# Expert layers on routed rows only: slots in DRAM, 23 tiles of 128 slots per layer, results scattered home

## What was changed

Each expert gets a region of 1,024 slots in a DRAM tensor `xs`. The router ranks each row within each of its two experts, and 16 indirect DMAs of GpSimd write the normalised row, its destination and its weight to its two slots. From the counts VectorE works out which expert and which slots each of 23 tiles covers; 23 tiles of 128 slots hold any routing of 1,024 rows to two of 8 experts. Per tile: load 128 slots, transpose, round and cut the input, the up product with the rows standing still and the expert's weights streaming, activation, transpose of the hidden units, the down product, weighting, and an indirect DMA that writes the rows home to a DRAM tensor `ys`. After 23 tiles `ys` is read back and the two results of a row are added to it. The cut weights of all 8 experts of a layer lie in one buffer, and are rounded by ScalarE and cut by GpSimd between the steps of attention. The loops of attention, which ran as hardware loops, are written out.

```diff
+NT = E + (2 * N - E) // P
+REGION = N
+XR = 5
+YR = 4
...
         @block.sync
+                sp.wait_ge(s["scattered"], 16 * 2 * T * (l + 1))
+                sp.wait_ge(s["map_ready"], l + 1)
+                for j in range(NT):
+                    r = j % XR
+                    if l or j >= XR:
+                        sp.wait_ge(s["yo_ready"], l * NT + (j - XR + 1 if j >= XR else 0))
+                    at = sp.value_load(row_i[0:1, j:j + 1], min_val=0, max_val=E * REGION)
+                    sp.dma_start(xt[r][:, :], xs[bass.ds(at, P), :]).then_inc(tile_loaded[r], 16)
+                for r in range(YR):
+                    sp.wait_ge(y_sent[r], 16 * used(YR, l + 1, r))
+                sp.dma_start(yb[:, :, :, :].rearrange("p t k d -> p (t k d)"),
+                             ys.rearrange("(p n) d -> p (n d)", p=P)).then_inc(s["yb_loaded"], 16)
...
         @block.gpsimd
+                for t in range(1 if l == 2 else 2, T):
                     if l == 2:
+                        context(t)
                     else:
+                        mask_keys(t)
+                    cut_low(l, t - 2) if l != 2 else cut_low(l, t - 1)
...
+                for t in range(T):
+                    for k in range(2):
+                        pool.indirect_dma_start(
+                            xs, bass.IndirectOffsetOnAxis(slot_i[:, 2 * t + k:2 * t + k + 1], 0), XM[:, t, k, :], None
+                        ).then_inc(s["scattered"], 16)
+                for j in range(NT):
+                    r = j % YR
+                    pool.wait_ge(s["yo_ready"], l * NT + j + 1)
+                    pool.indirect_dma_start(
+                        ys, bass.IndirectOffsetOnAxis(dest_i[:, j:j + 1], 0), yo[r][:, :], None,
+                        bounds_check=2 * N - 1, oob_is_err=False).then_inc(y_sent[r], 16)
...
         @block.tensor
+                def turn_input(j):
+                    r = j % XR
+                    pe.wait_ge(tile_loaded[r], 16 * (used(XR, l, j) + 1))
+                    if later(l, j - 1):
+                        pe.wait_ge(s["x_split"], n0 + max(0, j - 1))
+                    pe.transpose(psX[:, j % 2, :], xt[r][:, 0:D], c("ident")).then_inc(s["xT_done"], 1)
+
+                def up(j):
...
+                    where[j] = pe.value_load(expert_i[0:1, j:j + 1], min_val=0, max_val=E - 1)
+                    pe.wait_ge(s["x_split"], n0 + j + 1)
+                    n = UPW[l] // parts
+                    for b in range(parts):
...
+                        pe.matmul(o, xhi[j % 3][:, :], weights(j, 0, *cols), start=True, stop=False, ...)
+                        pe.matmul(o, xhi[j % 3][:, :], weights(j, 1, *cols), start=False, stop=False, ...)
+                        if l == 2:
+                            pe.matmul(o, pick2[:, j:j + 1].to_broadcast([P, P]), b2w[:, 0:HIDDEN[2]], ...)
+                        pe.matmul(o, xlo[j % 3][:, :], weights(j, 0, *cols), start=False, stop=True,
+                                  skip_group_check=True).then_inc(s["u_done"], 1)
+
+                def turn_hidden(j):
+                    pe.wait_ge(s["h_ready"], u0 + (j + 1) * parts)
...
+                    for k in range(KT[l]):
+                        mm = pe.transpose(psHT[:, j % 2, k * P:(k + 1) * P], hb[:, j % 2, k * P:(k + 1) * P], c("ident"))
+                    mm.then_inc(s["hT_done"], 1)
+
+                def down(j):
+                    pe.wait_ge(s["h_split"], n0 + j + 1)
...
+                    for k in range(KT[l]):
+                        pe.matmul(both, hhi[j % 3][:, k * P:(k + 1) * P], weights(j, None, a, a + P), ...)
+                    for k in range(KT[l]):
+                        mm = pe.matmul(one, hlo[j % 3][:, k * P:(k + 1) * P], weights(j, 0, a, a + P), ...)
+                    mm.then_inc(s["y_done"], 1)
+
+                turn_input(0)
+                turn_input(1)
+                up(0)
+                for i in range(NT + 2):
+                    if i + 1 < NT:
+                        up(i + 1)
+                    if i >= 2:
+                        down(i - 2)
+                    if i < NT:
+                        turn_hidden(i)
+                    if i + 2 < NT:
+                        turn_input(i + 2)
...
         @block.scalar
+                for i in range(NT + 3):
+                    if i < NT:
+                        gate(i)
+                    if 1 <= i <= NT:
+                        round_hidden(i - 1)
+                    if i >= 3:
+                        weigh(i - 3)
+                    if i + 2 < NT:
+                        round_input(i + 2)
...
         @block.vector
+                def weigh(j):
+                    dve.wait_ge(s["yl_ready"], n0 + j + 1)
+                    if used(YR, l, j):
+                        dve.wait_ge(y_sent[j % YR], 16 * used(YR, l, j))
+                    dve.scalar_tensor_tensor(yo[j % YR][:, :], psY[:, j % 2, 0, :], xt[j % XR][:, GAIN:GAIN + 1],
+                                             yl[:, j % 2, :], ALU.mult, ALU.add).then_inc(s["yo_ready"], 1)
+
+                for i in range(NT + 3):
+                    if i < NT:
+                        hidden(i)
+                    if 1 <= i <= NT:
+                        cut_hidden(i - 1)
+                    if i >= 3:
+                        weigh(i - 3)
+                    if i + 2 < NT:
+                        cut_input(i + 2)
+                dve.wait_ge(s["yb_loaded"], 16 * (l + 1))
+                link(dve.tensor_tensor(yb[:, :, 0, :], yb[:, :, 0, :], yb[:, :, 1, :], ALU.add))
+                for h in range(2):
+                    half = slice(h * T // 2, (h + 1) * T // 2)
+                    dve.tensor_tensor(X[:, half, :], X[:, half, :], yb[:, half, 0, :], ALU.add
+                                      ).then_inc(s["x_ready"], T // 2)
```

More of the change, by code:

```diff
@@ L51 @@
 HIDDEN = [256, 352, 512, 192]
[L54 to L60, removed]
+NT = E + (2 * N - E) // P
+REGION = N
+ROWS = E * REGION + P
+XW = D + 2
+DEST, GAIN = D, D + 1
+SKIP = 4096.0
+KT = [-(-h // P) for h in HIDDEN]
+UPW = [2 * HIDDEN[0], 2 * HIDDEN[1], HIDDEN[2], 2 * HIDDEN[3]]
+PW = [UPW[l] + P * KT[l] for l in range(LAYERS)]
+PARTS = [1, 2, 1, 1]
+UNITS = [NT * sum(PARTS[:l]) for l in range(LAYERS)]
+MADE = [HIDDEN[0], 0, 0, 0]
+PACK = [PW[l] - MADE[l] for l in range(LAYERS)]
+PACK_MAX = max(PACK)
+BIAS = HIDDEN[2] + D
 RING = 4
[L62 to L66, removed]
+XR = 5
+YR = 4
 CONSTS, PARAMS = {}, {}
@@ L80 @@
 N_CONST = columns(CONSTS, [("ident", P), ("hmask8", 16), ("hmask16", 8),
-                           ("upper", 64), ("limit", E), ("before", P), ("bsel", P), ("half", 2)])
+                           ("upper", 64), ("limit", E), ("choice", 2 * E), ("before", P), ("bsel", P), ("half", 2),
+                           ("region", E), ("blocks", E), ("upto", E * E), ("tile", NT), ("expert", E),
+                           ("row", 1), ("pair", 1), ("odd", 1), ("dest", 2 * T)])
 N_PARAM = columns(PARAMS, [("w0", 4 * P), ("bq0", 1), ("bk0", 1), ("bv0", 1),
@@ L136, in build @@
         kt2 = km[:, :, :].rearrange("p b n -> p (b n)").rearrange("p (j b h k) -> p j b h k", j=8, b=2, h=2)
[L137 to L158, removed]
@@ L159, in build @@
-        cmp1, cmp2 = (oT[:, 4 * i:4 * i + 4, :].rearrange("p j q -> p (j q)")
-                      .rearrange("p (t a b) -> p t a b", a=E, b=E) for i in range(2))
+        v2_both = sb("v2", [P, 2 * T * P // 16 * PAIR[8]])
+        v2 = {dk: v2_both[:, 0:2 * T * P // (2 * dk) * PAIR[dk]].rearrange("p (t b c) -> p t b c", t=T, b=2)
+              for dk in (8, 16)}
+        below_top, exps_r, score_r, keep_r, rank_r, square_sum, slot_f = (
+            sb(n, [P, T, E]) for n in ("below_top", "exps_r", "score_r", "keep_r", "rank_r", "square_sum", "slot_f"))
@@ L174, in build @@
[L174 to L179, removed]
+        slot_k = sb("slot_k", [P, 2 * T])
+        slot_i = sb("slot_i", [P, 2 * T], I32)
+        count, blocks, upto = (sb(n, [P, E]) for n in ("count", "blocks", "upto"))
@@ new lines, in build @@
+        cmp8 = sb("cmp8", [P, E, E])
+        expert_f, first_f, block_f, row_f, left_f, inval = (
+            sb(n, [P, NT]) for n in ("expert_f", "first_f", "block_f", "row_f", "left_f", "inval"))
+        expert_i = sb("expert_i", [P, NT], I32)
+        row_i = sb("row_i", [P, NT], I32)
+        dest_i = sb("dest_i", [P, NT], I32)
+        pack = [sb(f"pack{u}", [P, PACK_MAX]) for u in range(2)]
+        WB = sb("WB", [P, E * 2 * max(PW)], F32R)
+        b2raw = sb("b2raw", [P, BIAS])
+        b2hi = sb("b2hi", [P, BIAS], F32R)
@@ new lines, in build @@
+        onesf = sb("onesf", [P, 1])
+        b2w = sb("b2w", [P, BIAS], F32R)
+        pick2 = sb("pick2", [P, NT], F32R)
+        hb = sb("hb", [P, 2, 512])
+        zero = hb[:, :, :].rearrange("p r n -> p (r n)")[:, 0:ROWS // P * XW // 13]
+        b2cut = hb[:, :, :].rearrange("p r n -> p (r n)")[:, 0:BIAS]
+        with ExitStack() as attn:
+            diff = sb("diff", [P, 1024], within=attn)
```

(212 more changed lines are left out.)

515 lines of the change are left out of this document (200 added, 315 removed).

## The computation

```python
x = x + attention_l(layernorm(x), ctx)        # 16, 16, 16 and 8 heads
x = x + experts_l(layernorm(x))
# experts_0: silu(x A_e B_e) * (x U_e), then down;   hidden width 256
# experts_1: silu(x W1_e) * (x W3_e), then W2_e;     hidden width 352
# experts_2: relu(x w1_e + b1_e), then w2_e + b2_e;  hidden width 512
# experts_3: silu(a) * g, [a, g] = x c_fc_e, then c_proj_e; hidden width 192, 512 rows per expert at most
# y[row] = sum over the row's two experts of weight[row, e] * expert_e(row)
```

## Where the time went without the edit

| | |
|---|---|
| time, median of 3 runs | 884.95 us (884.62 to 889.78) |
| span of the profiled execution | 884.0 us |
| mean granted clock of TensorE | 0.873 of full speed |
| TensorE busy | 742.8 us (84%) |
| VectorE busy | 659.1 us (75%) |
| ScalarE busy | 363.2 us (41%) |
| GpSimd busy | 248.1 us (28%) |
| chain that ended last, share of TensorE | 65% |
| chain that ended last, share of VectorE | 19% |
| moved by DMA | 20.92 MB, mean 24 GB/s |

### One profiled run, no edit

The page is one execution under the profiler, slowest core; times in us unless marked ns, Lnnn a source line. Parts: engine busy times, 40 slices in busy tenths (PEclk is TensorE's granted clock), DMA queues, the critical chain, the costliest instruction groups (busy, mean ns, idle before and its releaser), DMA issues.

```text
span 884.0 us, 12380 instructions
## 1 busy us (share of the span) xinstructions
PE 742.8 (84%) x3922; PEld 526.9 (60%) x3922; DVE 659.1 (75%) x1194; ACT 363.2 (41%) x673; POOL 248.1 (28%) x189
## 2 busy tenths in 40 slices
PE   5998699998976978878699986888688988579987
PEld 3466366563665756656578865666566645455554
DVE  4675689976866888886677773688989678668885
ACT  3343544454432434435133442456556622224344
POOL 5761324426651122330100021122422044112221
PEclk9797799998975989999799998689989956569999
DMA  5000000130010010010000000001001000100000
GB/s 222 1 0 1 24 13 24 38 122 0 1 50 1 0 52 26 25 31 18 1 2 1 0 1 1 1 24 49 24 24 40 15 1 0 30 1 15 30 15 24
DMA packets 6134, 20.92 MB, mean 24 GB/s; under 512 B 688, under 2 KB 820, under 8 KB 5708
## 3 DMA queue, kind: packets, MB, share of 16 engines
q1 hardware_dynamic: 5948, 19.86, 6.9%
q10 hardware_dynamic: 144, 0.52, 0.1%
HBM read 19.86 MB, written 0.52 MB: 23 GB/s over the span
## 4 chain that ended last, share of the span: by engine, by line
PE 65%; DVE 19%; issue 10%; ACT 4%; DMA 1%; DVEq 0%; SPq 0%; ACTq 0%
PE PS L702 12%; PE PS L703 9%; PE PS L704 9%; PE PS L444 5%; PE PS L476 5%; DVE hlo L1403 4%; PE PS L464 3%; PE PS L585 2%; PE PS L537 2%; PE PS L594 2%; PE PS L696 2%; PE PS L558 2%; PE PS L547 2%; DVE km L1393 1%; PE PS L448 1%
## 5 line engine op out<-in xcount | busy, mean ns | idle before, releaser
L1403 DVE TENSOR_TENSOR hlo<-km,hhi 128x512 fp32r<-128x512 f32 (+2 forms) x176 | 150.4, 854 | 0.4
L361 POOL TENSOR_TENSOR whi<-pack,one 128x512 fp32r<-128x512 f32 (+3 forms) x32 | 50.8, 1587 | 324.0 <-PE PS L704 302.3
L991 ACT ACTIVATE probs<-PS 128x512 f32<-128x512 f32 (+2 forms) x112 | 66.8, 597 | 161.0 <-PE PS L704 161.0
L1001 ACT ACTIVATE hhi<-km 128x512 fp32r<-128x512 f32 (+2 forms) x176 | 109.7, 623 | 38.5 <-DVE km L1393 38.5
L1393 DVE TENSOR_TENSOR km<-probs,PS 128x512 f32<-128x512 f32 (+2 forms) x112 | 76.4, 682 | 51.0 <-ACT probs L991 51.0
L318 POOL TENSOR_TENSOR km<-kt,con 128x512 f32<-128x512 f32 x80 | 83.5, 1071 | 106.4 <-PE PS L448 29.9
L702 PE MATMUL PS<-hhi,whi 128*128 128x512 f32 (+2 forms) x176 | 81.1, 461 | 37.4 <-DVE hlo L1403 37.4
L702 PE MATMUL PS<-xhi,whi 128*128 128x512 f32 x176 | 76.1, 433 | 15.5 <-DVE km L1393 15.5
L702 PEld LDWEIGHTS PS<-hhi,whi 128*128 128x128 f32 (+2 forms) x176 | 34.8, 198 | 73.7 <-DVE hlo L1403 58.4
L704 PE MATMUL PS<-xhi,wlo 128*128 128x512 f32 x176 | 72.9, 414 | 0.0
L703 PE MATMUL PS<-xlo,whi 128*128 128x512 f32 x176 | 72.8, 414 | 0.0
(11 more groups left out here) (178 smaller groups left out, 1385.3 us busy)
## 6 DMA issues: line engine op xcount, KB each, us to landing
pack<-in_pack SPq DMA_DIRECT2D x8, 544.0 KB, 3.6
pack<-in_pack SPq DMA_DIRECT2D x8, 514.0 KB, 3.5
pack<-in_pack SPq DMA_DIRECT2D x8, 320.0 KB, 2.9
pack<-in_pack SPq DMA_DIRECT2D x8, 256.0 KB, 2.7
wid<-in_wide SPq DMA_DIRECT2D x1, 2048.0 KB, 8.0
par<-in_params SPq DMA_DIRECT2D x1, 1373.5 KB, 7.7
wid<-in_wb SPq DMA_DIRECT2D x1, 1024.0 KB, 10.0
kq<-in_ctxT ACTq DMA_DIRECT2D x1, 512.0 KB, 5.0
```

Source lines behind the costliest of these rows:

```text
L361: ins = pool.tensor_tensor(whi[u][:, M:M + W], pack[u][:, 0:W], one[:, :].to_broadcast([P, W]), ALU.mult)
L991: a = act.activation(dst, src, ACT.Silu)
L1001: act.activation(hhi[k % RING][0:m, :], hid[k % RING][0:m, :], ACT.Copy).then_inc(s["hhi_done"], 1)
L1403: dve.tensor_tensor(hlo[k % RING][0:m, :], hid[k % RING][0:m, :], hhi[k % RING][0:m, :].bitcast(F32), ALU.subtract).then_inc(s["h_done"], 1)
```

## On the chip

The changed kernel takes 1,022.0 us (median of 4 runs, 1,008.6 to 1,030.7) against 884.8 us. The profiled execution is the shortest of the four: its span is 1,006.8 us, 122.8 us more than before.

A forecast was written before the change was run, and what follows sets the result against it. Each tile's turn through five input buffers, not TensorE, was taken to bound the expert stages: 885 - 434 (old stages) + 460 (tiles) + 152 (around them) = 1,063, stated as 1,055 us, range 930 to 1,150.

The forecast's parts named there:

- TensorE's work falls and no longer sets the pace: Expert stages: about two thirds of TensorE's work goes, leaving 1.5 to 2.5 us a tile, 35 to 60 us per 23 tiles.
- a bubble of 1 us: Tiles, faster case: 1 us added to TensorE's 1.5 to 2.5 us of work to set each tile's time.
- Each tile once round a circle of about 5 us, 460 us for 92 tiles: Five input buffers: load of tile i+2 waits for VectorE's weighting of tile i-3; 23 x 5 x 4 = 460 us.
- issue and landing of the load: Part of each tile's turn through the input buffers: 2.2 us for 66 KB, against 2.7 us for 256 KB.
- the two VectorE passes: Part of each tile's turn: hidden product and cut of newer tiles before the weighting, 0.4 to 0.7 us each.
- Counting, scatters, first load, fill, drain and read back, 38 us a layer: Ahead of and behind the tiles: 16 serial scatters at 1.1 us each and the rest, 152 us in all.
- fill and drain: Three tiles per layer, counted within the 38 us a layer around the tiles, with no price of their own.
- Attention unchanged: Outside the expert stages: the forecast's sum has no term for attention.
- The faster side: loads far enough ahead, 830 us: Tiles: TensorE work and bubble set about 260 us, scatters cost 0.4 us; about 830 us; faster by over 1%: 0.15.

## Afterwards

### Why the prediction was right

The forecast was 1,055 us, slower, with the measured 1,022 inside its range; its terms sum to 1,063, and it gives no reason for the 8 less. The main cause is the one it named: with five input buffers a tile's load is asked for only when an older tile has been weighted, and TensorE waits for it, in nearly every tile of layers 0 and 3 and in about every second one of layers 1 and 2; so a tile takes 5.0 us. With six buffers the kernel took 901.8 us, 113 less (counted, as everywhere here, from 1,014.3 us, the changed kernel without its two slowest runs); with eight, 905.4. Both also moved the buffer of the read back; putting the weighting first in VectorE's and ScalarE's step for each tile, which moved none, took away 54 us.

- **TensorE's work falls and no longer sets the pace.** Right in layers 0 and 3, half right in 1 and 2. TensorE's busy time fell from 742.8 to 613.1 us, and it was busy in 60% to 72% of the tile stretches, from a layer's first load to its read back. But in layers 1 and 2 it waited for a load in only 11 and 12 of 23 tiles, and the chain there holds one tile's products in every second tile. The forecast gave a tile's products 1.5 to 2.5 us and a bubble of 1 us, in which TensorE waits for the cut input; with six buffers, where they do set the pace, layer 0 took 2.58 us a tile, with 0.84 us of it the bubble, and layer 3, at the lower clock, 3.58.
- **Each tile once round a circle of about 5 us, 460 us for 92 tiles.** Measured 460.8 us; so close a hit is in part luck. In layers 0 and 3 the circle is the forecast one, 4.5 to 5.2 us from load to load: VectorE weights a tile, the freed buffer is loaded, the rows are transposed, rounded and cut, and VectorE does two passes on other tiles before the next weighting. In the turn followed in layer 0, issue and landing of the load, 2.2 in the forecast, took 0.73 and 1.81 us, 2.54 together; the start of the transpose to the end of the input's cut took 1.1 for 1; the two VectorE passes, 0.8 to 1.4 in the forecast, added 0.72, as they overlap. In layers 1 and 2 the chain goes round once in two tiles, 10.0 to 11.0 us from load to load, with 3.9 us of TensorE's work on one tile in it, which the forecast had not seen; that this too gives 5 us a tile does not follow from its sum.
- **Counting, scatters, first load, fill, drain and read back, 38 us a layer.** Right in kind, too large. Measured: 137.4 us in the four layers, of which the old kernel's own way from the router to its tiles and from them to the next layer took 33 (467.4 us from the choice of experts to the next layer, less the 434 of its four expert stages); so 104 us were added where 152 were forecast. The scatter was well sized: 1.27 us apart, of which GpSimd is held 0.97, for the 1.1 of the estimate; with each scatter done twice the kernel took 85 us longer. The 48 us too many are probably fill and drain, three tiles a layer or 12 tiles of 4 to 5 us: the forecast put them here, and they lie inside the 460.8 us from the first load to the read back. As it gave them no price of their own, this stays an inference.
- **Attention unchanged.** The forecast put nothing there. All but the experts took 8.0 us less. With this the sum closes: 884.0 - 434 + 460.8 + 104 - 8 = 1,007, the span of the profiled execution.
- **The faster side: loads far enough ahead, 830 us.** (By its own terms it comes to 818: 885 - 434 + 260 + 107.) The condition, met with six or eight buffers, gave 902 and 905 us. What it had too small is the tile: 260 us for 92 tiles, where the tile stretches with six buffers sum to 348.2, 3.8 us a tile. Its scatters were too cheap, 0.4 us where 1.27 were measured, but all that stands around the tiles came to 106 us, and 107 is what it had (152 less 64 scatters at 0.7 us less each). So even with the circle broken, work on 36% of the row slots (23 x 128 in place of 8 x 1,024) leaves the kernel 1.5% slower than before (interval 0.3% to 2.7%).

A 65 KB load took 1.8 us and a 1,024 KB read back only 4.8. From these two, an estimate: 1.6 us of a load do not grow with its bytes, and the circle pays them at each of its loads. The Trainium skill, "DMA: Bandwidth & Descriptors", section "Anatomy of one DMA — SWDGE (gpsimd) path", gives about 2.0 us fixed for a transfer issued by GpSimd, most of it the receipt of the write, plus the bytes at 436 GB/s. The trace about agrees: GpSimd's scatters of 65 KB landed 2.3 us after their issue. The same section of the Trainium skill calls the making of descriptors "small, variable". Here the measurement decides: GpSimd was held 0.97 us for each 128 rows, and the scatters followed one another at 1.27 us; how much of that is the making of descriptors no run here shows.

The low granted clock is not the cause in layers 0 and 3. With five buffers the tile stretches of layers 0 and 3 had 0.56 and 0.55, near the lower of TensorE's two levels (1.2 of 2.4 GHz), with gaps in nearly every tile: in layer 3 TensorE waited 18.2 us for loads behind the first tile's and 17.8 us for the cut of the input. With six buffers layer 3 ran at 0.50 and was 18.6 us shorter all the same. In layer 0 a tile took 4.78 us with five buffers, 3.90 with six while 0.50 was granted, and 2.58 once the clock had risen: the sixth buffer took away 0.9 us a tile at the same clock, and the clock 1.3 more. Whether the sixth buffer also brought the clock up was not tried.

### What to carry to other kernels

When a change takes most of the work from the engine that sets the pace, follow one buffer round its ring: count the steps from its release to the instruction that needs the next load, on every engine in program order. If load, transpose and in-order work of that turn are longer than the tile's work, the ring sets the pace, and one buffer more can undo most of the loss (113 us here). Do it for each layer: the same 5 us a tile came about in two ways here. Gathering rows through DRAM costs a serial sum per layer (scatters, landing, read back; 137 us here in four layers, of which the kernel before had 33) that must be set against the work saved before the tiles are looked at.

### What the runs showed of the hardware

- An indirect write of 128 rows of 520 bytes held GpSimd 0.97 us, and the next began 1.27 us after the start of the one before, in all four layers (the first of all held it 1.16 us).
- SyncE took 0.73 us from the end of the weighting that released it to the start of the load, with a register read from on-chip memory (0.27 us) in between, and 1.15 us in the turn after the one shown; a load's issue is not free when it stands in a circle.
- With six buffers layer 3 was granted 0.50 throughout its tiles, the lower of the two levels, and layer 0 0.87 in the mean: 0.50 up to about 148 us, in the last 7.8 us of which TensorE was busy for 6.1, and 1.00, the upper level, from 160 us on. A tile has the same steps in both, with other widths. Why one stayed low and the other rose was not tried.
